# Attention scores by row tiles of TensorE, two units at a time, in a float32 kernel on eight cores

## Time and profile before

| what | value |
|---|---|
| median of 3 runs | 393.2 us (391.98 to 393.4) |
| the profiled execution's own time | 393.62 us |
| its span on the slowest core | 391.8 us (all cores: 386.4 to 391.8 us) |
| TensorE (PE) busy | 357.0 us, 91% |
| VectorE (DVE) busy | 277.4 us, 71% |
| ScalarE (ACT) busy | 168.4 us, 43% |
| GpSimd (POOL) busy | 126.7 us, 32% |
| chain that ended last | PE 56%, DVE 16%, issue 13%, ACT 4%, DMA 4%, POOL 4% |

### The profile page before, as it was taken

One profiled execution on the slowest core, in us unless ns is written; L12 is line 12 of the kernel. 1 busy time (PEld: TensorE's weight loads), 2 busy tenths in 40 slices (PEclk: granted clock), 3 DMA queues, 4 the chain that ended last, 5 costly groups with the idle time before them and its releaser, 6 DMA issues.

```text
span 391.8 us, 4475 instructions; the slowest of 8 cores (386.4 to 391.8 us)
## 1 busy us (share of the span) xinstructions
PE 357.0 (91%) x1612; PEld 245.7 (63%) x1612; DVE 277.4 (71%) x388; ACT 168.4 (43%) x274; POOL 126.7 (32%) x125
## 2 busy tenths in 40 slices
PE   0496999999999989899999999987799999999896
PEld 0374866655655545455544567866587878887675
DVE  2795455477878889788779529589688263579875
ACT  1292333475666447555766735332044232114210
POOL 0173000015414432241003179848140220056440
PEclk9999899999999999999999999999699999999999
DMA  7938000320150202020081000500002000000023
GB/s 166 278 147 213 3 0 2 109 54 0 44 225 1 55 0 54 2 54 0 6 275 42 2 0 0 215 2 1 0 2 107 2 2 0 0 3 0 0 83 134
DMA packets 8086, 22.34 MB, mean 57 GB/s; under 512 B 1280, under 2 KB 1792, under 8 KB 7168
## 3 DMA queue, kind: packets, MB, share of 16 engines
q1 hardware_dynamic: 8064, 22.05, 18.6%
HBM read 15.76 MB, written 2.10 MB: 46 GB/s over the span
## 4 chain that ended last, share of the span: by engine, by line
PE 56%; DVE 16%; issue 13%; ACT 4%; DMA 4%; POOL 4%; SPq 0%; DVEq 0%; POOLq 0%; ACTq 0%
PE fill L396 23%; PE scores L396 12%; PE scores L448 9%; PE pv_ps L464 8%; DVE neg_max L928 4%; POOL total L1390 2%; DMA kk<-kk 2%; DMA x_in<-in_x 2%; DVE nf_line L950 2%; ACT probs L785 2%; ACT kk L743 2%; DVE vec_split L1076 1%; DVE centred_t L1067 1%; PE pv_ps L582 1%; DVE scaled L1240 1%
## 5 line engine op out<-in xcount | busy, mean ns | idle before, releaser
L785 ACT ACTIVATE probs<-scores,neg_max 128x1024 f32<-128x1024 f32 x64 | 71.5, 1118 | 83.9 <-DVE neg_max L928 83.6
L928 DVE TENSOR_REDUCE neg_max<-scores 128x1 f32<-128x1024 f32 x64 | 77.0, 1220 | 22.6 <-PE scores L448 21.8
L448 PE MATMUL scores<-qq,kk 128*128 128x512 f32 x256 | 72.6, 407 | 3.2 <-DMA kk<-kk 2.2
L448 PEld LDWEIGHTS scores<-qq,kk 128*128 128x128 f32 x256 | 45.8, 188 | 35.3 <-issue 18.2
L464 PE MATMUL pv_ps<-probs,vs 128*64 128x512 f32 x256 | 62.0, 605 | 3.3 <-POOL vs L1354 3.3
L1354 POOL TENSOR_TENSOR vs<-v_sb,inv_sum 128x128 f32<-128x128 f32 x32 | 12.8, 400 | 129.9 <-DVE inv_sum L1033 129.9
L396 PE MATMUL fill<-xn,wqk 128*128 128x512 f32 x168 | 44.4, 406 | 0.8 <-ACT xn L770 0.8
L396 PEld LDWEIGHTS fill<-xn,wqk 128*128 128x128 f32 x168 | 32.7, 196 | 9.5 <-issue 1.9
L464 PEld LDWEIGHTS pv_ps<-probs,vs 128*64 128x64 f32 x256 | 15.5, 136 | 33.3 <-issue 26.1
L396 PE MATMUL fill<-wv,xn 128*128 128x512 f32 x96 | 25.1, 414 | 1.3 <-DVE qq L906 1.3
L396 PE MATMUL scores<-wkv,t_split 128*128 128x512 f32 x96 | 25.1, 416 | 0.0
(11 more groups left out here) (177 smaller groups left out, 590.2 us busy)
## 6 DMA issues: line engine op xcount, KB each, us to landing
kk<-kk SPq DMA_DIRECT2D x16, 256.0 KB, 3.7
x_in<-in_x SPq DMA_DIRECT2D x8, 256.0 KB, 8.2
raw_qk<-in_w_qk SPq DMA_DIRECT2D x4, 512.0 KB, 13.5
wkv_raw<-in_w_kv SPq DMA_DIRECT2D x1, 2048.0 KB, 9.7
x_res<-in_x SPq DMA_DIRECT2D x4, 512.0 KB, 7.9
out<-tok SPq DMA_DIRECT2D x7, 256.0 KB, 2.3
raw_v<-in_w_v SPq DMA_DIRECT2D x1, 1024.0 KB, 10.3
raw_p<-in_w_proj SPq DMA_DIRECT2D x1, 1024.0 KB, 8.2
```

The source lines that it names most:

```text
L448: mm = pe.matmul(s_ps[h][:, cols(half)], kk[:, h, part, s * P:(s + 1) * P], qq[:, pair % 2, h, cols(half)], start=(part == HI), stop=(part ...
L785: nc.scalar.activation(probs[:, k % 2, h, :], s_ps[h][:, :], ACT.Exp, bias=neg_max[:, k % 2, h:h + 1], accum_out=row_sum[:, k % 2, h:h + 1 ...
L928: nc.vector.tensor_reduce(neg_max[:, k % 2, h:h + 1], s_ps[h][:, :], AX_X, ALU.max, negate=True)\
```

```diff
 FILL = {
-    0: [(("V", 1), WHOLE), (("V", 2), WHOLE)],
-    1: [(("V", 3), WHOLE), (("V", 4), WHOLE)],
-    2: [(("V", 5), WHOLE), (("V", 6), WHOLE)],
-    3: [(("V", 7), WHOLE), (("Q", 1, 0), WHOLE)],
-    4: [(("K", 1, 0), WHOLE)],
-    5: [(("Q", 1, 1), FIRST)],
-    6: [(("Q", 1, 1), SECOND)],
-    7: [(("K", 1, 1), FIRST)],
-    8: [(("K", 1, 1), SECOND)],
+    0: ([("V", 1)], [("V", 2)]),
+    1: ([("Q", 1, 0), ("V", 3)], [("V", 4)]),
+    2: ([("Q", 1, 1), ("V", 5)], [("V", 6)]),
+    3: ([("K", 1, 0), ("V", 7)], []),
 }
-for _n, _tile in enumerate(QK_ORDER[8:]):
-    FILL[9 + 2 * _n] = [(_tile, FIRST)]
-    FILL[10 + 2 * _n] = [(_tile, SECOND)]
-W_MEAN_AT = (25, 26)
-for _half, _k in enumerate(W_MEAN_AT):
-    FILL[_k] = [(("W", _half), WHOLE)]
...
+for _n, _tile in enumerate(QK_ORDER[7:]):
+    FILL[4 + _n] = ([_tile], [])
+FILL[13] = ([("W", 0), ("W", 1)], [])
+EARLY_H = {14: [(0, (0, 1))], 15: [(0, (2,)), (1, (0, 1))]}
+
+
+def pv_banks(pair):
+
+    return (0, 1) if pair % 2 == 0 else (2, 3)
...
-W_SUM = {11: [(0, 1)], 13: [(0, 2)], 15: [(0, 3)], 17: [(1, 1)], 19: [(1, 2)], 21: [(1, 3)]}
+W_SUM = {13 + 2 * n: (n // 3, n % 3 + 1) for n in range(6)}
...
-        probs = place("probs", 144, [P, 2, 2, L])
+        probs = [place(f"probs{n}", at, [P, 2, L]) for n, at in enumerate((144, 152, 208))]
...
-            def copy_k(pair, half):
-
-                sp.wait_ge(evacuated["QK"], tile_count(("K", pair, half))[1])
-                c = cols(half)
-                sp.dma_start(kk[64:128, 0, :, c].bitcast(F32), kk[0:64, 0, :, c].bitcast(F32)).then_inc(k_copied[half], 16)
-                sp.dma_start(kk[0:64, 1, :, c].bitcast(F32), kk[64:128, 1, :, c].bitcast(F32)).then_inc(k_copied[half], 16)
-
...
-            def scores(k, h):
+            def scores(k):
                 pair, s = k // SC, k % SC
-                if s == 0 and h == 0:
-
-                    pe.wait_ge(evacuated["QK"], tile_count(("Q", pair, 1))[1])
-                if s % 4 == 0 and h == 0:
-                    pe.wait_ge(k_copied[s // 4], 32 * (pair + 1))
-                if k > 0:
-
-                    pe.wait_ge(exp_done[h], k)
+                if s % 4 == 0:
+
+                    pe.wait_ge(evacuated["QK"], max(tile_count(("Q", pair, 1))[1], tile_count(("K", pair, s // 4))[1]))
                 for half in range(2):
-                    for part in (HI, LO):
-                        mm = pe.matmul(s_ps[h][:, cols(half)], kk[:, h, part, s * P:(s + 1) * P], qq[:, pair % 2, h, cols(half)],
-                                       start=(part == HI), stop=(part == LO))
-                mm.then_inc(scores_ready[h], 1)
+                    if k > 0:
+
+                        pe.wait_ge(exp_done[half], 2 * k)
+                    for n, (a, m) in enumerate(SPLITS):
+                        for h in range(2):
+                            rows = slice(HD * h, HD * (h + 1))
+                            mm = pe.matmul(s_ps[half][:, cols(h)], kk[rows, pair % 2, a, s * P:(s + 1) * P],
+                                           qq[rows, pair % 2, m, cols(half)], start=(n == 0), stop=(n == len(SPLITS) - 1))
+                    mm.then_inc(scores_ready[half], 1)
             def values(k):
                 pair, s = k // SC, k % SC
-
-                pe.wait_ge(vs_ready, k + 1)
                 for half in range(2):
-                    if k == 0:
-
-                        pe.wait_ge(evacuated["QK"], 4)
-                    elif s == 0:
-
-                        pe.wait_ge(a_raw, 2 * (pair - 1) + half + 1)
+                    bank = pv_banks(pair)[half]
+                    if s == 0:
+
+                        pe.wait_ge(*left_bank(bank_user_before(("PV", pair, half))))
+                    pe.wait_ge(vs_ready, 2 * k + half + 1)
                     for h in range(2):
-                        mm = pe.matmul(pv_ps[64 * h:64 * h + 64, cols(half)], vs[:, k % 2, h * HD:(h + 1) * HD],
-                                       probs[:, k % 2, h, cols(half)], start=(s == 0), stop=(s == SC - 1))
+                        mm = pe.matmul(tile_ps[bank][64 * h:64 * h + 64, :], vs[:, k % 2, half, h * HD:(h + 1) * HD],
+                                       probs[k % DEEP][:, h, cols(half)], start=(s == 0), stop=(s == SC - 1))
                 mm.then_inc(pv_done, 1)
...
-            for k in range(UNITS):
-                fill = FILL.get(k, [])
-                scores(k, 0)
-                for t, chunks in fill[:1]:
-                    fill_tile(t, chunks)
-                if k in EARLY_H:
-                    projection(0, [EARLY_H[k]])
-                scores(k, 1)
-                if k > 0:
-                    values(k - 1)
-                for t, chunks in fill[1:]:
-                    fill_tile(t, chunks)
+            for duo in range(DUOS):
+                first, second = FILL.get(duo, ([], []))
+                scores(2 * duo)
+                for t in first:
+                    fill_tile(t, WHOLE)
+                for j, chunks in EARLY_H.get(duo, ()):
+                    projection(j, chunks)
+                scores(2 * duo + 1)
+                for t in second:
+                    fill_tile(t, WHOLE)
+                if duo > 0:
+                    values(2 * duo - 1)
+                values(2 * duo)
...
+            def exponentials(k, half, h):
+                act.wait_ge(max_ready[half], k + 1)
+                if k >= DEEP:
+
+                    act.wait_ge(pv_done, k - DEEP + 1)
+                at = k % DEEP
+                nc.scalar.activation(probs[at][:, h, cols(half)], s_ps[half][:, cols(h)], ACT.Exp, bias=neg_max[:, at, half, h:h + 1],
+                                     accum_out=row_sum[:, at, half, h:h + 1]).then_inc(exp_done[half], 1)
+
+            def half_weights(k):
+                act.wait_ge(shift_ready, k + 1)
+                at = k % DEEP
+                nc.scalar.activation(half_weight[:, at, :, :], max_shift[:, at, :, :], ACT.Exp).then_inc(weight_ready, 1)
+
             for k in range(UNITS):
-                for h in range(2):
-                    act.wait_ge(max_ready[h], k + 1)
-                    if k >= 2:
-
-                        act.wait_ge(pv_done, k - 1)
-                    nc.scalar.activation(probs[:, k % 2, h, :], s_ps[h][:, :], ACT.Exp, bias=neg_max[:, k % 2, h:h + 1],
-                                         accum_out=row_sum[:, k % 2, h:h + 1]).then_inc(exp_done[h], 1)
-                    if h == 1 and k % SC == 0 and k > 0:
-                        attention_hi(k // SC - 1)
-                    for t in finished(k, h):
-                        if t[0] in "QK":
-                            qk_tile(t)
+                exponentials(k, 0, 0)
+                exponentials(k, 0, 1)
+                exponentials(k, 1, 0)
+                half_weights(k)
+                exponentials(k, 1, 1)
+                if k % 2 == 0:
+                    for t in tiles_of("QK", k // 2, 0):
+                        qk_tile(t)
                 if k % SC == 1 and k > SC:
+                    attention_hi(k // SC - 1)
+                if k % SC == 2 and k > SC:
                     attention_hi_of_raw(k // SC - 1)
-                if k < 3:
...
             def qk_tile(t):
                 kind, pair, half = t
                 dve.wait_ge(qk_tile_hi, QK_ORDER.index(t) + 1)
-                ps = tile_ps[FILL_BANK[t]]
-                for h in range(2):
-                    rows, other = slice(64 * h, 64 * h + 64), slice(64 - 64 * h, 128 - 64 * h)
-                    if kind == "K":
-                        hi, dst, add = kk[rows, h, HI, cols(half)], kk[rows, h, LO, cols(half)], bias0[rows, BK, pair:pair + 1]
-                    else:
-
-                        hi, dst = qq[rows, pair % 2, h, cols(half)], qq[other, pair % 2, h, cols(half)]
-                        add = bq_scaled[rows, pair:pair + 1]
-                    ins = nc.vector.scalar_tensor_tensor(out=dst, in0=ps[rows, :], scalar=add, in1=hi.bitcast(F32),
-                                                         op0=ALU.add, op1=ALU.subtract)
-                ins.then_inc(evacuated["QK"], 1)
+                ps = tile_ps[BANK[t]]
+                side = qk_side[kind]
+                add = bias0[:, BK, pair:pair + 1] if kind == "K" else bq_scaled[:, pair:pair + 1]
+                nc.vector.scalar_tensor_tensor(out=side[:, pair % 2, LO, cols(half)], in0=ps, scalar=add,
+                                               in1=side[:, pair % 2, HI, cols(half)].bitcast(F32), op0=ALU.add, op1=ALU.subtract)\
+                    .then_inc(evacuated["QK"], 1)
...
-            def maximum(k, h):
-                dve.wait_ge(scores_ready[h], k + 1)
-                nc.vector.tensor_reduce(neg_max[:, k % 2, h:h + 1], s_ps[h][:, :], AX_X, ALU.max, negate=True)\
-                    .then_inc(max_ready[h], 1)
+            def maximum(k, half):
+                dve.wait_ge(scores_ready[half], k + 1)
```

(238 more changed lines are left out.)

14 lines of the change are left out of this document (6 added, 8 removed).

## The result

The changed kernel took 396.0 us (median of 4 runs, 395.8 to 396.7) against 393.3 us: a ratio of 1.0077, with a 95% interval of 1.0049 to 1.0105. It is a little slower; 377 us and a range of 364 to 391 had been forecast.

The account below looks back on a forecast made before the run. TensorE was taken to set the pace during attention, at 5.27 us a unit. From 393 us, 17 to 18 us for scores and copies of k came off and 2 us for stalls were added: 377 us, range 364 to 391.

Parts of the forecast that it names:

- The change leaves the fill and the product with v as long as they are: TensorE during attention: half a fill tile stays at 1.37 us and the product with v at 1.86 us per unit.
- with better packing of whole fill tiles paying for the rest: Fill tiles during attention: packing them whole was to pay for stalls beyond the 2 us allowed; no size of its own.
- the price of the scores: TensorE's score matmuls: twelve in overlapping row-half pairs take 1.56 us, not 2.04; saves 0.48 us a unit, 15 us in 32.
- the copies of k: Before the first scores: the copies go, and with them the 2.2 us that the scores waited for them.
- 2 us for stalls: Attention's longer chain from scores to scaled v: mostly hidden behind another unit's product, so only 2 us were added.
- the price of a late chain: Chain from scores to scaled v: if 1 us late in each of 16 groups, 16 us go back, nearly nothing won.

## Why the prediction was wrong

- **Main cause: a fill tile waited for a bank, and the clock fell.** The change made a group's third fill tile wait for a PSUM bank that VectorE freed only after the maxima of the group's second unit. In two of the early groups TensorE stood idle for 3.65 us and then took 5.43 and 4.61 us for a fill tile of 3.0 us, part of it at a granted clock of 1.2 GHz. With the freeing alone moved ahead in VectorE's program, the kernel went from 396.0 to 385.0 us, without the wait and with a clock of 1.00 there. These 11 us are what turned a gain into a loss. The step of the prediction that failed is "The change leaves the fill and the product with v as long as they are": it looked at how long a tile's matmuls are and not at what frees the bank that the tile writes. The 2 us that the sum left for stalls, "with better packing of whole fill tiles paying for the rest", held no such wait. The stage with up to three tiles a group, units 0 to 7, took 65.6 us after and 59.6 before, with half a tile less to do; with the bank freed early it took 54.2.

- **Right: the price of the scores.** If matmuls on the two row halves overlap, the prediction said, a pair takes the 0.26 us of one, and a unit's twelve take 1.56 us. They took 1.59 us, against 2.04 us for the eight full ones before, so 0.45 us less in each of 32 units, 14 us. The Trainium skill, "TensorEngine Tiling (Array Packing)", section "Tiling Modes", says that tiles operate independently and may run matmuls in parallel; the trace agrees, with 0.13 us a matmul where a full one took 0.26. No run issued the 64-row matmuls without alternating, so that the alternation is what gives this is not shown by itself.

- **Right, but too small: the copies of k.** The prediction counted the 2.2 us that the first scores waited for them, and that wait is gone. The wait had cost more than itself. In the kernel before, the fill tile behind the wait took 4.50 us and not about 3.0, and the granted clock read 0.50 from 40 to 43 us:

```profile
38.59 1.17 PE L448 MATMUL scores<-qq,kk 128*128 128x512 f32 x4 [2.24 <-DMA kk<-kk]
39.59 4.50 PE L396 MATMUL fill<-wv,xn 128*128 128x512 f32 x12
```

The changed kernel's first tile there took 3.01 us. The first scores began 1.2 us earlier in the profiled execution, but the variants of the changed kernel, which are the same up to there, began theirs anywhere from 35.9 to 38.1 us, so that difference shows nothing.

- **Wrong in size: 2 us for stalls.** From unit 12 to 23 the changed kernel took 66.6 us; at the 9.7 us of an unhindered group of two units it would be 58.3. The unpacking of NF4 weights holds those 8 us: with the bank freed early and the unpacking cut to 16 of 512 columns the kernel took 376.7 us and these units 58.6, with VectorE's part (the folds) alone cut 377.8 us. The kernel before lost time there too: 67.7 us for the same twelve units, against 63.7 at its unhindered 5.31 us each. No run took the unpacking out of that kernel, but it runs there, and TensorE's only waits in that stretch are for scaled v and for exponentials. So about 4 of the 8 us are new. That the longer chain across VectorE, GpSimd and ScalarE is why the same folds now cost twice as much is likely, not shown. The forecast had put the price of a late chain at 1 us a group; it was 1.4 us in six groups.

- **Wrong in size as well: the end of attention.** From unit 24 to the last product with v, with little fill left, the changed kernel took 44.9 us where the shorter scores and the added matmuls would have kept it at the 40.7 us of before. In 2.7 of these 4.2 us TensorE waits for exponentials, which it did not do there before. This belongs to the same 2 us for stalls. It stayed at 43.9 us with the unpacking cut, and no run changed this stage by itself.

- **What the losses make up.** The forecast lay 16 us below the kernel before; with the bank freed early the kernel lay 8 us below it, at 385.0. About 4 us more in units 12 to 23 than before and 4 us from unit 24 on are the rest. That the run with the unpacking cut came to 376.7 us, the forecast of 377, is partly luck: it leaves out work that delays the kernel before as well.

- **Not the cause.** Two other suspects were tried and cost nothing that shows: with the six weight sums back on VectorE the kernel took 395.7 us, and with the unit's last exponential taken ahead of the small one 395.7 us. Both together with the bank freed early gave 384.1 us, 0.9 us less than the bank alone.

- **Still open.** Whether VectorE's folds delay the attention by their own time or by way of GpSimd was not told apart. With the bank freed early, GpSimd's lines waited only 1.9 us for folds between 106 and 182 us, but each took longer (803 ns against 621 with the folds cut), and row sums came later. The unpacking was not put into other units, and why TensorE waits for exponentials from unit 24 on was not tried.

## What to carry to other kernels

When a change reorders work on a shared buffer, follow for each new writer which instruction frees the buffer, and what stands ahead of that instruction in its engine's program; here two maxima of a later unit stood there, and it cost 11 us while VectorE was often idle. Work that only fills time on one engine is not free where a chain passes through that engine's queue. And a stage that is uniform in the plan should be read by stretches: four units here ran nearly as forecast, and the stages before and behind them held the loss.

## What the runs showed of the hardware

A wait of 3.65 us on TensorE cost more than itself: the mean granted clock was 0.72 and 0.86 over the 12 us around the two waits, 0.50 (1.2 GHz) in the slices of 1 us right behind the first, and the two tiles behind the waits took 4 us longer in sum. Without the waits the clock stayed at 1.00. In the kernel before, a wait of 2.24 us for the copies of k was followed by the same: 0.50 from 40 to 43 us and a tile of 4.50 us for 3.0.

GpSimd and VectorE slowed each other. With the bank freed early and the folds whole, a GpSimd line of 128 x 512 took 803 ns in the mean; with the folds cut to 16 columns the same line took 621 ns. A fold that starts from zero (its second input) took 1.02 us there and 0.69 us in the kernel before, whose lines took 617 to 625 ns; so the slowing came with the change. The timeline with the bank freed early shows two overlapping pairs, and in each the one that starts later is the longer:

```profile
142.37 0.62 POOL L1325 TENSOR_SCALAR nf_line<-nf_q 128x512 f32<-128x512 int32 x1
142.59 0.94 DVE L955 SCALAR_TENSOR_TENSOR nf_w<-nf_line,nf_w 128x512 f32<-128x512 f32 x1
...
143.45 0.68 DVE L951 SCALAR_TENSOR_TENSOR nf_upper<-nf_line,nf_upper 128x512 f32<-128x512 f32 x1
...
143.61 1.00 POOL L1325 TENSOR_SCALAR nf_line<-nf_q 128x512 f32<-128x512 int32 x1 [0.62 <-DVE nf_w L955]
```

The Trainium skill, "SBUF — State Buffer", section "SBUF: two separate sides", says that a VectorE operation with two SBUF inputs and a GpSimd operation that reads SBUF contend for one pair of ports, and that the one that starts later is held up; the trace agrees, with 0.94 us for a fold that came second and 0.68 us for one that came first, 1.00 and 0.62 us for the lines.
